# Second graph convolution: the edge sums as three bf16 products in place of one fp32 product

## What was changed

In the second pass the ring holds each edge row as three bf16 parts, high, middle and low, whose sum is the fp32 row, and the select matrices are bf16. ScalarE writes the high part from PSUM (`high`, lag 4), VectorE takes the rest in fp32 (`take_rest`, lag 5), ScalarE casts it to the middle part (`middle`, lag 6), and VectorE subtracts that for the low part (`low`, lag 7). `sums` does three bf16 products for each fp32 product of before. A is 9 in place of 7. `weigh` now waits for `take_rest` of two steps before in place of the one ring write. Two small bf16 tables for the select matrices are made once in the planning pass.

```diff
--- before.py
+++ after.py
@@ -1156,6 +1156,9 @@
             for q, ps in enumerate((psa, psb)):
                 dve.wait_ge(s_place, q + 1)
                 link(v.tensor_tensor(k.place[:, :].rearrange("p (t q) -> p t q", q=B)[:, :, q], ps[:, 0:TILES], tile_no[:, 0:TILES], ALU.subtract))
+            link(v.tensor_copy(k.lane_h[:, :], k.lane[:, :]))
+            for n in range(2):
+                link(v.tensor_scalar(k.place_h[:, :, n], k.place[:, :], -1.0, 200.0, ALU.max, ALU.min))
             dve.wait_ge(s_place, 3)
             link(v.tensor_reduce(total[:, 0:1], k.ps_sum[:, 0, 0:4], op=ALU.add, axis=AX.X))
             link(v.tensor_scalar(total[:, 0:1], total[:, 0:1], 0.0, None, ALU.is_gt))
@@ -1264,6 +1267,14 @@
                            k.place[:, bass.ds(i * T * B, T * B)].unsqueeze(2).to_broadcast([P, T * B, P]), ALU.is_equal)
 
 
+def write_select_pairs(v, k, select, i, slot):
+
+    shape = [P, T * B, P // 2, 2]
+    return v.tensor_tensor(select[:, slot, :, :].rearrange("p t (n c) -> p t n c", c=2),
+                           k.lane_h[:, :].rearrange("p (n c) -> p n c", c=2).unsqueeze(1).to_broadcast(shape),
+                           k.place_h[:, bass.ds(i * T * B, T * B), :].unsqueeze(2).to_broadcast(shape), ALU.is_equal)
+
+
 def bank(ps, s):
 
     return ps[:, T * (s % 2):T * (s % 2) + T, :]
@@ -1542,7 +1553,7 @@
 
     nc = k.nc
     sb = k.own
-    A, L = 7, 4
+    A, L, PARTS = 9, 4, 3
     rounds, AFTER = Rounds(A + L + 2), LEAD + A + L + 5
     longer = Rounds(AFTER + 1)
     TURNS = STEPS + A
@@ -1551,13 +1562,14 @@
     stage, x, res, y = sb("stage", [P, 8, B, D]), sb("node_x", [P, 8, T, D]), sb("res", [P, 8, T, D]), sb("y", [P, 4, T, D])
     ahead = sb("ahead", [P, 8, D])
     plain_t, h_t = sb("plain_t", [P, 2, B, D]), sb("h_t", [P, 4, T, D])
-    ring, select = sb("ring", [P, RING * D]), sb("select", [P, 4, T * B, P])
+    ring, select = sb("ring", [P, PARTS, RING * D], BF16), sb("select", [P, 4, T * B, P], BF16)
+    rest = sb("rest", [P, 2, B, D])
     s_got = [k.lasting_sem(f"{name}_got{s}") for s in range(8)]
     s_ahead, s_kept = [k.lasting_sem(f"{name}_ahead{s}") for s in range(8)], [k.sem(f"{name}_kept{s}") for s in range(8)]
     s_landed = k.sem(f"{name}_landed")
     s_x, s_res, s_stored = ([k.sem(f"{name}_{n}{s}") for s in range(c)] for n, c in (("x", 8), ("res", 8), ("stored", 4)))
-    s_turned, s_columns, s_eproduct, s_edges, s_select, s_product, s_biased, s_y = (k.sem(f"{name}_{n}") for n in (
-        "turned", "columns", "edge_product", "edges", "select", "product", "biased", "y"))
+    s_turned, s_columns, s_eproduct, s_high, s_rest, s_middle, s_edges, s_select, s_product, s_biased, s_y = (k.sem(f"{name}_{n}") for n in (
+        "turned", "columns", "edge_product", "high", "rest", "middle", "edges", "select", "product", "biased", "y"))
     EDGE, NODE = 0, A
 
     def has_edges(n):
@@ -1621,7 +1633,22 @@
             def choose(i, s):
                 if known(i, 4):
                     dve.wait_ge(s_product, i - 3)
-                write_select(v, k, select, i, s % 4).then_inc(s_select, 1)
+                write_select_pairs(v, k, select, i, s % 4).then_inc(s_select, 1)
+
+            def take_rest(e, s):
+
+                dve.wait_ge(s_high, e + 1)
+                if known(e, 2):
+                    dve.wait_ge(s_edges, e - 1)
+                for q in range(B):
+                    made = v.scalar_tensor_tensor(rest[:, s % 2, q, :], k.ps_sum[:, s % 2, q * D:(q + 1) * D], k.share_col[:, bass.ds(e * B + q, 1)],
+                                                  ring[:, 0, ring_at(e, q, 1)], ALU.mult, ALU.subtract)
+                made.then_inc(s_rest, 1)
+
+            def low(e, s):
+                dve.wait_ge(s_middle, e + 1)
+                v.tensor_tensor(ring[:, 2, ring_at(e, 0, B)], rest[:, s % 2, :, :].rearrange("p q n -> p (q n)"), ring[:, 1, ring_at(e, 0, B)],
+                                ALU.subtract).then_inc(s_edges, 1)
 
             def add_bias(i, s):
                 dve.wait_ge(s_res[s], uses_last(i, s, 8))
@@ -1634,7 +1661,8 @@
                     dve.wait_ge(s_stored[s % 4], uses(i - 4, s, 4, 1))
                 v.tensor_tensor(y[:, s % 4, :, :], bank(k.ps_c, s), res[:, s, :, :], ALU.add).then_inc(s_y, 1)
 
-            rounds.run(dve, ((NODE + L + 1, finish, STEPS), (NODE + L - 1, choose, STEPS), (NODE + L, add_bias, STEPS)))
+            rounds.run(dve, ((NODE + L + 1, finish, STEPS), (EDGE + 7, low, STEPS), (NODE + L - 1, choose, STEPS), (EDGE + 5, take_rest, STEPS),
+                             (NODE + L, add_bias, STEPS)))
 
         @block.scalar
         @k.only("sorted")
@@ -1654,14 +1682,18 @@
                     made = sc.activation(h_t[:, (s - A) % 4, :, :], bank(k.ps_a, s), ACT.Relu, bias=k.conv_bias[:, 0:1])
                 made.then_inc(s_columns, 1)
 
-            def into_ring(e, s):
+            def high(e, s):
                 act.wait_ge(s_eproduct, e + 1)
                 for q in range(B):
-                    made = sc.activation(ring[:, ring_at(e, q, 1)], k.ps_sum[:, s % 2, q * D:(q + 1) * D], ACT.Copy,
+                    made = sc.activation(ring[:, 0, ring_at(e, q, 1)], k.ps_sum[:, s % 2, q * D:(q + 1) * D], ACT.Copy,
                                          scale=k.share_col[:, bass.ds(e * B + q, 1)])
-                made.then_inc(s_edges, 1)
-
-            rounds.run(act, ((EDGE + 4, into_ring, STEPS), (2, columns, TURNS)))
+                made.then_inc(s_high, 1)
+
+            def middle(e, s):
+                act.wait_ge(s_rest, e + 1)
+                sc.activation(ring[:, 1, ring_at(e, 0, B)], rest[:, s % 2, :, :].rearrange("p q n -> p (q n)"), ACT.Copy).then_inc(s_middle, 1)
+
+            rounds.run(act, ((EDGE + 4, high, STEPS), (2, columns, TURNS), (EDGE + 6, middle, STEPS)))
 
         @block.tensor
         @k.only("sorted")
@@ -1685,7 +1717,7 @@
             def weigh(e, s):
                 pe.wait_ge(s_columns, e + 1)
                 if known(e, 2):
-                    pe.wait_ge(s_edges, e - 1)
+                    pe.wait_ge(s_rest, e - 1)
                 for q in range(B):
                     last = t.matmul(k.ps_sum[:, s % 2, q * D:(q + 1) * D], plain_t[:, s % 2, q, :], k.W["L0_gnn_W_conv1"], start=True, stop=True)
                 last.then_inc(s_eproduct, 1)
@@ -1701,8 +1733,9 @@
                 for j in range(T):
                     t.matmul(where[:, j, :], h_t[:, s % 4, j, :], k.W["L0_gnn_W_lin1"], start=True, stop=False)
                     for q in range(B):
-                        last = t.matmul(where[:, j, :], select[:, s % 4, j * B + q, :], ring[:, bass.ds(places[j * B + q], D)],
-                                        start=False, stop=(q == B - 1))
+                        for part in range(PARTS):
+                            last = t.matmul(where[:, j, :], select[:, s % 4, j * B + q, :], ring[:, part, bass.ds(places[j * B + q], D)],
+                                            start=False, stop=(q == B - 1 and part == PARTS - 1))
                 last.then_inc(s_product, 1)
 
             rounds.run(pe, ((EDGE + 3, weigh, STEPS), (1, turn, TURNS), (NODE + L, sums, STEPS)))
@@ -2056,6 +2089,7 @@
         k.lane_i, k.lane = k.sb("lane_i", [P, P], I32), k.sb("lane", [P, P])
         k.share_col = k.sb("share_col", [P, 4 * P])
         k.slots, k.place = k.sb("slots", [1, TILES * B], I32), k.sb("place", [P, TILES * B])
+        k.lane_h, k.place_h = k.sb("lane_h", [P, P], BF16), k.sb("place_h", [P, TILES * B, 2], BF16)
         k.paths = k.sb("paths", [1, 2], I32)
         with k.one_pass():
             load_constants(k, a)
```

## What the kernel has to compute

```python
def _mean_aggregate(x, src, dst, n_nodes):
    summed = jax.ops.segment_sum(x[src], dst, num_segments=n_nodes)
    cnt = jax.ops.segment_sum(jnp.ones((src.shape[0],), x.dtype), dst, num_segments=n_nodes)
    return summed / jnp.maximum(cnt, 1.0)[:, None]
...
for i, (Wc, bc, Wl, bl) in enumerate(layers):      # two convolutions
    agg = _mean_aggregate(x, src, dst, n)
    h = jnp.einsum('nd,od->no', agg, Wc) + bc
    x = jnp.einsum('nd,od->no', x, Wl) + bl + h
    if i != n_convs - 1:
        x = jax.nn.relu(x)
```

## Baseline

| | |
|---|---|
| time, median of three | 4747.14 us |
| profiled execution, its time | 4759.02 us |
| its span | 4757.2 us |
| `sums` of the second pass, first to last start | 929.9 to 1692.5 us |
| mean granted TensorE clock | 0.928 |
| TensorE matmul busy | 4139.5 us (87%) |
| VectorE busy | 3904.1 us (82%) |
| ScalarE busy | 3063.2 us (64%) |
| GpSimd busy | 3183.7 us (67%) |

### Its profile

How to read it: one execution, slowest core, us unless ns; L and a number is a source line. 1 busy time by engine, 2 the same in 40 slices (tenths; PEclk the granted TensorE clock), 3 DMA queues, 4 the chain that set the end, 5 groups by cost and what they waited for, 6 DMA issues and landing times. The chain is left out here.

```text
span 4757.2 us, 128126 instructions
## 1 busy us (share of the span) xinstructions
PE 4139.5 (87%) x29078; PEld 3560.9 (75%) x29079; DVE 3904.1 (82%) x13167; ACT 3063.2 (64%) x8460; POOL 3183.7 (67%) x3407
## 2 busy tenths in 40 slices
PE   2899999799999957777777776999979999969998
PEld 1899999799999946566666664666658888858887
DVE  4899999466566658888888886999969999958887
ACT  0899999544333435555555555999945555558886
POOL 1777776377777737777777774444478888667774
PEclk9899999899999978888788787999979999989999
DMA  1677777599898935555445556999958888879997
GB/s 56 188 246 243 247 243 245 162 270 265 258 266 256 272 95 83 82 82 82 81 82 83 82 81 147 297 298 297 292 117 196 197 195 197 190 179 252 252 252 197
DMA packets 1528948, 904.40 MB, mean 190 GB/s; under 512 B 142413, under 2 KB 1472368, under 8 KB 1528792
## 3 DMA queue, kind: packets, MB, share of 16 engines
q1 hardware_dynamic: 1409623, 745.99, 56.6%
q0 software_dynamic: 119168, 156.70, 19.0%
HBM read 550.85 MB, written 351.47 MB: 190 GB/s over the span
## 5 line engine op out<-in xcount | busy, mean ns | idle before, releaser
L1263 DVE TENSOR_TENSOR select<-lane,place 128x1024 f32<-128x1024 f32 x784 | 954.4, 1218 | 23.1 <-PEq L118 15.0
L619 POOL DMA_INDIRECT sums<-summed,sidx x392 | 628.7, 1604 | 132.1 <-issue 117.6
L1336 POOL DMA_INDIRECT stage<-x,src_col x392 | 445.1, 1135 | 279.8 <-issue 141.5
L1766 POOL DMA_INDIRECT stage<-table,src_col x392 | 495.9, 1265 | 99.0 <-issue 83.5
L1606 POOL DMA_INDIRECT stage<-table,src_col x392 | 398.6, 1017 | 152.8 <-issue 147.0
L1974 POOL DMA_INDIRECT stage<-table,src_col x392 | 399.9, 1020 | 130.7 <-issue 124.9
L1495 PE MATMUL ps_c<-ring,select 128*128 x3136 | 479.6, 276 | 0.0
L1704 PE MATMUL ps_c<-ring,select 128*128 x3136 | 478.2, 275 | 0.0
L1927 PEld LDWEIGHTS ps_c<-ring,select 128*128 128x128 f32 x3136 | 382.4, 192 | 95.2 <-issue 95.2
L2038 PEld LDWEIGHTS ps_c<-ring,select 128*128 128x128 f32 x3136 | 382.7, 192 | 94.3 <-issue 94.3
L912 POOL TENSOR_TENSOR x<-x,bias 128x512 f32<-128x512 f32 x196 | 254.4, 1298 | 295.8 <-POOLq L58 295.8
(11 more groups left out here) (241 smaller groups left out, 12097.0 us busy)
## 6 DMA issues: line engine op xcount, KB each, us to landing
table<-y SPq DMA_DIRECT2D x390, 264.0 KB, 4.8
node_x<-table SPq DMA_DIRECT2D x390, 264.0 KB, 3.8
table<-y SPq DMA_DIRECT2D x390, 256.0 KB, 3.2
sums<-zeros SPq DMA_DIRECT2D x195, 264.0 KB
agg<-sums SPq DMA_DIRECT2D x195, 264.0 KB, 5.1
node_x<-x SPq DMA_DIRECT2D x195, 256.0 KB, 3.0
node_x<-table SPq DMA_DIRECT2D x195, 256.0 KB, 3.9
res<-x SPq DMA_DIRECT2D x195, 256.0 KB
```

Of the source, the lines that this page charges most:

```text
L619: pool.indirect_dma_start(out=sums, out_offset=bass.IndirectOffsetOnAxis(ap=sidx[:, s, q:q + 1], axis=0), in_=summed[:, s, q, :], in_offse ...
L1263: return v.tensor_tensor(select[:, slot, :, :], k.lane[:, :].unsqueeze(1).to_broadcast([P, T * B, P]), k.place[:, bass.ds(i * T * B, T * B ...
L1336: pool.indirect_dma_start(out=stage[:, s, q, :], out_offset=None, in_=table, in_offset=bass.IndirectOffsetOnAxis(ap=k.src_col[:, e * B + q ...
L1766: pool.indirect_dma_start(out=stage[:, s, q, :], out_offset=None, in_=table, in_offset=bass.IndirectOffsetOnAxis(ap=k.src_col[:, e * B + q ...
```

## Timing with the edit

New time over old: 1.1286, so slower.

The changed kernel takes 5365.27 us (median; 5354.07 to 5365.89), against 4749.86 us for the kernel before in the same rounds: a ratio of 1.1286, 95% interval 1.1271 to 1.13. It is 12.9% slower. Its profiled execution took 5365.23 us, span 5363.5 us.

What follows compares the result with a forecast made beforehand. TensorE, 97% busy, set the old pace; the change closes a loop with VectorE: 3.37 + 2.7 = 6.1 us a round, or 6.8 at lower clock, adding 430 to 570 us over 196 rounds: 5230 us, 5090 to 5400.

Steps and rivals of the forecast that it cites:

- closed loop: Second pass: the edge product waits for VectorE's take_rest in the same round, TensorE standing still; 196 rounds take 430 to 570 us more.
- The chain on VectorE: Second pass, each round: finish, low, choose and two take_rest, 2.4 to 3.0 us, plus some 0.3 us of signals and first load.
- TensorE's share of the round: Second pass: eight fp32 products of about 0.222 us become 24 bf16 ones of about 0.057 us; 3.78 falls to about 3.37 us.
- a sequencer that can't feed 24 short products: TensorE in the second pass: failing to feed the 24 bf16 products of a round would add more time; no size given.
- The clock: Second pass: a granted clock falling to 0.82, as in the filter stage, makes the round 6.8 us instead of 6.1 us.
- The strongest way to the other side: Second pass: VectorE's parts run a round earlier, loop open, TensorE keeps its pace: 196 x 8 x 0.05 us saved, 4670 us; faster 0.05.

## Looking back

### Why the prediction was right, and by which step its centre was low

**The main cause is a closed loop between TensorE and VectorE, and it was forecast.** The edge product of a round (`weigh`) waits for `take_rest`, which VectorE runs in the same round behind `finish`, and `finish` waits for TensorE's last product of the round before. So VectorE's 2.3 us and TensorE's work stand one behind the other. The changed kernel took 5365.27 us against 4749.86 us, where 5230 us (5090 to 5400) was forecast. Its profile has TensorE idle 435.6 us ahead of the edge product, all of it ended by `take_rest`. With `low` and `take_rest` moved ahead of `finish` on VectorE, and every product and cast kept, it took 4882.14 us: 483 of the 615 us are back. With one such wait added to the kernel before, and nothing else, 4752.74 us became 5301.64 us. So the loop is enough by itself, and the parts, products and casts without it cost 129 us (4882.14 - 4752.74).

**The chain on VectorE was sized from like shapes, and rather high.** The steps of it were put at 0.69, 0.46, 0.65 to 1.22 and 2 x 0.34 us, and 2.7 us was used with its signals. The trace has 0.69 (`finish`), 0.41 (`low`), 0.68 (`choose`) and 0.60 us (both `take_rest`), and with overlap 2.29 us from the start of `finish` to the edge product. `choose` goes at about double rate: 683 ns for 1024 bf16 elements, 1219 ns for 1024 fp32 ones in the passes that were not changed. The Trainium skill, "VectorE: DVE Perf Modes", section "The perf-mode tier table", has `tensor_tensor` at 2x for bf16 in SBUF and 1x for fp32; the trace agrees.

**The step that failed is TensorE's share of the round.** The prediction took a bf16 product at 0.057 us, from eight long products of the planning stage halved for full clock, so that TensorE's round would fall from 3.78 to 3.37 us. (The profile has granted clock 1.00 for that stretch, but four fp32 transposes right behind took 1.06 us, as they did at 0.50 in the changed kernel, and 0.60 us at 1.00 there; so the halving was sound.) With the loop open and the clock at 1.00, TensorE's round measured 4.42 us from edge product to edge product (1402.51 to 1406.93; 4.51 us is the mean of the pass), 1.05 us more than forecast and longer than the fp32 round. The product itself had been priced rightly: where instructions are queued, products start 0.056 us apart. What had no price is the feed. The trace has an address instruction for every product, 24 a round where there were 8, and they start 0.12 us apart; where TensorE has caught up with them its products start 0.12 us apart too. On average over a round a product takes 0.098 us, and three of them 0.295 us where one fp32 product took 0.222 us. With addresses fixed at compile time, and the ring no longer read, a product takes 0.063 us on average and the kernel 4757.37 us. The prediction named a sequencer that can't feed 24 short products, but put no time to it; the two kernels differ by 125 us. The Trainium skill, "TensorE: Matmul & The Clock Gate", section "Back-to-back issue gap", gives about 81 ns for each pair of weight load and matmul of 128 columns in a sustained stream. Averaged over a tile the runs lie on both sides of it, 0.063 us at fixed addresses and 0.098 us at register addresses, and the measurement decides.

**The clock was a small term.** 6.8 us a round was forecast for a granted clock of 0.82. The pass had 0.94. Of 184 rounds from edge product to edge product, 132 ran wholly at full clock and took 6.88 us on average (6.84 us from 1401.77 to 1408.61); 52 ran in part at half clock and took 7.70 us (7.54 us from 1506.92 to 1514.46). The mean of all is 7.11 us, so the clock costs some 0.23 us. The sum as measured: 4.51 us of TensorE (from the kernel with the loop open), 2.37 us more in a full-clock round, which is VectorE's chain with its signals, and 0.23 us of clock: 7.11 us. Forecast were 3.37 + 2.7 = 6.1 us, and 6.8 us with the low clock. The chain was high by 0.3 us and TensorE low by 1.1 us. The time, 135 us above the centre, stayed in the range because its upper end allowed for a lower clock than the pass had: that the number held is therefore partly luck, two misses of opposite sign and room that was meant for something else.

**The gain that the change could have had was not there either.** The strongest way to the other side was put at 4670 us, for TensorE keeping its pace with products of 0.171 us for three. With the loop open and addresses fixed, products at 0.063 us, the kernel took 4757.37 us, no less than before (ratio 1.001, interval 0.9997 to 1.0024). TensorE's own work was then 3.55 us of a 3.86 us round; of the rest most is waiting for gathered rows (40.0 us in 75 waits in the pass), with the DMA engines at 0.91 of their time, as they were in the pass before the change (0.91). The next limit stood less than 0.1 us a round below the old one (3.86 against 3.91 us).

### What to carry to other kernels

When a stage is split over two engines in a kernel of rounds, write down for each wait in which round it is met and what stands ahead of it in that engine's program order; a wait that leads, through any in-order engine, back to the waiter's own last work of the round adds the two engines' times, however idle both look in the profile. Here the order of five calls was worth 483 us. Before trading one product for several short ones, take the price of the short one from a stream of the same kind, with its weight load and its address from a register, as its columns give it only while instructions are queued; and read the busy share of the next limit, which caps the gain.

### What the runs showed of the hardware

- An address from a register costs a short product dear. Queued, 128 x 128 bf16 products with their weight loads start 0.056 us apart; with an address instruction each and nothing queued they start 0.12 us apart, both at granted clock 1.00. Over four tiles that is 0.063 us a product at fixed addresses and 0.098 us at register addresses. After a stretch at half clock, with address instructions 1.0 to 1.4 us ahead, the same register-addressed products came at 0.61 us a tile, as quickly as those at fixed addresses (0.60 us).
- A shorter round of work can lower the clock enough to lose most of what it saved: taking 16 of 24 bf16 products out of the closed loop, waits unchanged, took the granted clock of the pass from 0.94 to 0.76 and the round only from 6.97 to 6.59 us (the pass over its 195 rounds). The edge products of a round at the lower level (1.2 GHz) took 1.19 us, those at 2.4 GHz 0.68 us.
- The kernel before with the wait alone had granted clock 0.90 and the changed kernel 0.94, although its wait (2.0 us) was the shorter and TensorE was busier (71% against 67% of the pass). Why is left open; it was not tried.
